# Sobel and log-exp layers on one core: statistics of eight chunks of the next image taken in the Sobel phase, four boxed chunks instead of two

**Trace summary.** How to read it: one execution, slowest core, us unless ns; L and a number is a source line. 1 busy time by engine, 2 the same in 40 slices (tenths; PEclk the granted TensorE clock), 3 DMA queues, 4 the chain that set the end, 5 groups by cost and what they waited for, 6 DMA issues and landing times.

```text
span 3841.4 us, 40590 instructions
## 1 busy us (share of the span) xinstructions
PE 3480.9 (91%) x7808; PEld 1404.5 (37%) x7808; DVE 3574.1 (93%) x4576; ACT 3321.1 (86%) x3745; POOL 2132.4 (56%) x1032
## 2 busy tenths in 40 slices
PE   4989989899898998989989799898998989899898
PEld 1424334243343433434334243343433334333343
DVE  8989999999999999999999899999999989899995
ACT  3988979899798997989979799798997979979798
POOL 3646556465564655547455465554645546455463
PEclk9999999999999999999999999999999999999999
DMA  5072270823608045090550905509064180632704
GB/s 222 0 294 111 110 296 1 322 82 145 261 12 355 38 187 218 12 372 21 204 202 23 361 21 200 205 23 382 0 238 167 59 347 0 256 149 79 283 0 175
DMA packets 87247, 618.01 MB, mean 161 GB/s; under 512 B 9664, under 2 KB 12096, under 8 KB 12096
## 3 DMA queue, kind: packets, MB, share of 16 engines
q1 hardware_dynamic: 87232, 617.88, 41.0%
HBM read 270.76 MB, written 268.44 MB: 140 GB/s over the span
## 4 chain that ended last, share of the span: by engine, by line
DVE 48%; issue 16%; DMA 16%; ACT 8%; PE 7%; DVEq 4%; SPq 1%; ACTq 0%
DVE box L341 14%; DVE image L371 12%; DMA out<-image 12%; DVE work L360 6%; DVE psum L366 6%; DMA image<-x 4%; DVE bn L294 4%; PE psum L630 4%; DVE image L424 3%; DVE work L356 1%; PE psum L620 1%; ACT work L544 1%; ACT psum L504 1%; ACT pair_sum L544 1%; ACT psum L548 1%
## 5 line engine op out<-in xcount | busy, mean ns | idle before, releaser
L243 POOL TENSOR_TENSOR pair_sum<-image 128x1024 f32 (+1 forms) x512 | 1561.4, 3050 | 998.8 <-DVE work L360 484.1
L593 PE MATMUL psum<-box,plus 128*128 128x512 f32 x2048 | 1098.8, 618 | 0.6 <-DVE box L341 0.6
L603 PE MATMUL psum<-box,minus 128*128 128x512 f32 x1792 | 915.4, 592 | 0.0
L424 DVE TENSOR_TENSOR image<-psum,image 128x1024 f32 (+1 forms) x512 | 618.3, 1210 | 103.4 <-ACT psum L548 103.4
L500 ACT ACTIVATE work<-work 128x1024 f32<-128x1024 f32 x512 | 540.9, 1057 | 190.7 <-DVE work L360 126.8
L371 DVE SCALAR_TENSOR_TENSOR image<-psum,bias_sb,image 128x1024 f32 (+1 forms) x512 | 651.4, 1272 | 21.2 <-ACT psum L509 21.2
L341 DVE TENSOR_TENSOR box<-pair_sum 128x1028 f32<-128x1028 f32 x512 | 623.1, 1217 | 7.4 <-ACT pair_sum L493 7.4
L360 DVE TENSOR_TENSOR work<-box 128x1024 f32<-128x1024 f32 x384 | 595.5, 1551 | 0.0
L509 ACT ACTIVATE psum<-psum,eps_sobel,sx 128x1024 f32<-128x1024 f32 x512 | 591.1, 1154 | 0.0
L548 ACT ACTIVATE psum<-psum 128x1024 f32<-128x1024 f32 x512 | 516.2, 1008 | 63.8 <-PE psum L630 46.7
L514 ACT ACTIVATE psum<-image,sx 128x1024 f32 (+1 forms) x512 | 566.5, 1107 | 3.1 <-DVE image L371 3.1
(11 more groups left out here) (63 smaller groups left out, 2245.3 us busy)
## 6 DMA issues: line engine op xcount, KB each, us to landing
out<-image SPq DMA_DIRECT2D x256, 1024.0 KB, 9.0
image<-x SPq DMA_DIRECT2D x165, 1024.0 KB, 8.2
late<-x SPq DMA_DIRECT2D x30, 2048.0 KB, 9.8
image<-late SPq DMA_DIRECT2D x60, 1024.0 KB
image<-x SPq DMA_DIRECT2D x8, 2048.0 KB, 11.1
box<-x SPq DMA_DIRECT2D x15, 1024.0 KB, 4.8
image<-box SPq DMA_DIRECT2D x15, 1024.0 KB, 7.3
image<-x SPq DMA_DIRECT2D x32, 64.0 KB, 2.6
```

The costliest lines, as they stand in the source:

```text
L243: nc.gpsimd.tensor_tensor(pair_sum[:, u, :, 1:W + 1], rows3(k), rows3(k, ahead=1), ALU.add).then_inc(pairs_done, 1)
L424: v.tensor_tensor(rows(k), psum[z][:], rows(k), ALU.add).then_inc(final, 1)
L593: nc.tensor.matmul(dst, plus[:], box[:, r:r + BROWS, 1:W + 1], start=True, stop=False)
L603: i = nc.tensor.matmul(dst, minus[:], box[:, r - 1:r - 1 + BROWS, 0:W], start=False, stop=True)
```

**Old kernel.**

| what | value |
|---|---|
| time, median of 3 runs | 3851.35 us (3826.15 to 3860.42) |
| the profiled execution's own time | 3843.19 us |
| span of its profile | 3841.4 us |
| granted TensorE clock, mean share of full speed | 0.978 |
| TensorE busy | 3480.9 us, 91% |
| VectorE busy | 3574.1 us, 93% |
| ScalarE busy | 3321.1 us, 86% |
| GpSimd busy | 2132.4 us, 56% |
| hardware DMA queue | 617.88 MB, 41.0% of 16 engines |

**Computes.**

```python
def _gn(v, G=32, eps=1e-5):            # mean and variance over a group of 2 channels, whole image
    ...
    return ((g - m) / jnp.sqrt(s + eps)).reshape(v.shape)

def _L0_conv_ref(x):                   # depthwise Sobel, zero padding
    ...
    return jnp.sqrt(gx * gx + gy * gy + EPS)

def _L1_conv_ref(x, exp_param, bias):
    xr = jax.nn.relu(x) + 0.1
    logx = jnp.log(xr)
    return jnp.exp(jnp.einsum('bihw,ij->bjhw', logx, E)) + bias

def reference(x, L1_conv_exp_param, L1_conv_bias):   # x: 16 x 64 x 256 x 256, float32
    x = x + _L0_conv_ref(_gn(x))
    x = x + _L1_conv_ref(_gn(x), L1_conv_exp_param, L1_conv_bias)
    return x
```

**Change tried.** In the Sobel phase of image n, chunks 12 to 19 of image n+1 are loaded into `late`, and their statistics are taken there, one `bn_stats` in each of the steps 8 to 23. Then `late` is loaded with chunks 24 to 31 as before. Four chunks (20 to 23) instead of two go into `box` and are copied out by two transfers instead of one. In the output phase statistics are taken of 24 chunks instead of 32: 8 of `late`, 4 of `box`, and chunks 0 to 11 where they lie in the image. Chunks 12 to 19 are loaded into the image again there, without statistics. GpSimd's loops over pairs are unrolled, and it waits for all chunk loads ahead of row sum 11.

```diff
--- before.py
+++ after.py
@@ -29,15 +29,16 @@
     LATE = 8
     RING = 4
     EARLY = CH - LATE
-    BOXED = EARLY - 2
-    LAG = LATE + 2
+    BOXED = EARLY - RING
+    FRONT = BOXED - LATE
+    LAG = LATE + RING
     LN_BUFS = 4
     FILL = 4
     FLT_MAX = 3.4028234e38
 
     WARM_A, WARM_Y, WARM_B = 2, 5, 3
     assert 2 * C == P and HALF % (2 * ROWS) == 0 and BANK % W == 0 and EARLY % 4 == 0 and LATE % GROUP == 0
-    assert (CH - LAG - 2) % 4 == 0 and BN == 2
+    assert FRONT % 4 == 0 and LAG + FRONT + 2 <= CH and BN == 2
 
     with ExitStack() as ctx:
         def sb(name, shape):
@@ -89,13 +90,14 @@
         mix_zero = sem("mix_zero")
         halo_in = sem("halo_in")
         chunk_in = [sem("chunk_in0"), sem("chunk_in1")]
+        stage_loaded = sem("stage_loaded")
         late_loaded = sem("late_loaded")
         late_in = sem("late_in")
         boxed_loaded = sem("boxed_loaded")
         boxed_in = sem("boxed_in")
         chunk_out = [sem("chunk_out0"), sem("chunk_out1")]
         FIRST_IN = [(EARLY // GROUP + 1) // 2 * 16, EARLY // GROUP // 2 * 16]
-        PAIR_IN = [EARLY // 4 * 16, (EARLY // 4 - 1) * 16]
+        PAIR_IN = BOXED // 4 * 16
         PAIR_OUT = CH // 4 * 16
         bn_done = sem("bn_done")
         x_stat = sem("x_stat")
@@ -192,12 +194,15 @@
 
                 sp.wait_ge(late_in, n * LATE_IN + LATE_IN)
                 for g in range(LATE // GROUP):
+                    load(n + 1, (FRONT + g * GROUP) // 2, late[:, g * GROUP * N:(g + 1) * GROUP * N], GROUP // 2, stage_loaded)
+                sp.wait_ge(bn_done, n * CH + CH + LATE)
+                for g in range(LATE // GROUP):
                     load(n + 1, (EARLY + g * GROUP) // 2, late[:, g * GROUP * N:(g + 1) * GROUP * N], GROUP // 2, late_loaded)
                 sp.wait_ge(pairs_done, n * CH + CH)
                 halos(n + 1)
                 sp.wait_ge(q_ready, n * CH + CH)
                 sp.wait_ge(p_ready, n * CH + CH)
-                load(n + 1, BOXED // 2, box_flat[:, 0:2 * N], 1, boxed_loaded)
+                load(n + 1, BOXED // 2, box_flat[:, 0:RING * N], RING // 2, boxed_loaded)
                 store(n, 0, 0)
                 store(n, 1, 1)
 
@@ -205,18 +210,19 @@
 
                     stored(n, quad, v)
 
-                    sp.wait_ge(chunk_in[v], n * PAIR_IN[v] + (16 * quad + FIRST_IN[v]))
+                    sp.wait_ge(chunk_in[v], n * PAIR_IN + (16 * quad + FIRST_IN[v]))
                     load(n + 1, pair, place(2 * pair, 2), 1, chunk_in[v])
                     store(n, pair + 2, v)
 
-                with sp.Fori(0, EARLY // 4 - 1) as t:
+                with sp.Fori(0, BOXED // 4) as t:
                     for v in range(2):
                         replace(2 * t + v, t, v)
-                replace(EARLY // 2 - 2, EARLY // 4 - 1, 0)
-                stored(n, EARLY // 4 - 1, 1)
-                sp.wait_ge(boxed_loaded, n * 16 + 16)
-                sp.dma_start(place(BOXED, 2), box_flat[:, 0:2 * N]).then_inc(boxed_in, 16)
-                store(n, EARLY // 2 + 1, 1)
+                for v in range(2):
+                    stored(n, BOXED // 4, v)
+                    if v == 0:
+                        sp.wait_ge(boxed_loaded, n * 16 + 16)
+                    sp.dma_start(place(BOXED + 2 * v, 2), box_flat[:, 2 * v * N:(2 * v + 2) * N]).then_inc(boxed_in, 16)
+                    store(n, EARLY // 2 + v, v)
                 for pair in range(EARLY // 2, PAIRS):
                     stored(n, pair // 2, pair % 2)
                     sp.wait_ge(late_loaded, n * LATE_LOADED + LATE_LOADED)
@@ -238,7 +244,7 @@
                 nc.gpsimd.memset(t[:], v).then_inc(const_set, 1)
 
             def pair_rows(n, k, u):
-                if not (isinstance(k, int) and k < 2):
+                if k >= 2:
                     pool.wait_ge(p_ready, n * CH + k - 1)
                 nc.gpsimd.tensor_tensor(pair_sum[:, u, :, 1:W + 1], rows3(k), rows3(k, ahead=1),
                                         ALU.add).then_inc(pairs_done, 1)
@@ -256,16 +262,18 @@
                     clamp(n, k)
 
             def rest_of_pairs(n):
-                with pool.Fori(0, EARLY // 2 - 2) as t:
-                    for u in range(2):
-                        pair_rows(n, 2 * t + 2 + u, u)
+                for k in range(2, FRONT - 1):
+                    pair_rows(n, k, k % 2)
+                for v in range(2):
+                    pool.wait_ge(chunk_in[v], n * PAIR_IN + FIRST_IN[v])
+                for k in range(FRONT - 1, EARLY - 2):
+                    pair_rows(n, k, k % 2)
                 pair_rows(n, EARLY - 2, 0)
+
                 pool.wait_ge(late_in, n * LATE_IN + LATE_IN)
                 pair_rows(n, EARLY - 1, 1)
-                with pool.Fori(0, LATE // 2 - 1) as t:
-                    for u in range(2):
-                        pair_rows(n, 2 * t + EARLY + u, u)
-                pair_rows(n, CH - 2, 0)
+                for k in range(EARLY, CH - 1):
+                    pair_rows(n, k, k % 2)
                 pool.wait_ge(padded, n * PADS + PADS)
                 pool.wait_ge(halo_in, n * 32 + 32)
                 pair_rows(n, CH - 1, 1)
@@ -277,7 +285,7 @@
                 rest_of_pairs(n)
                 clamps(n)
 
-                pool.wait_ge(bn_done, n * CH + CH + LAG + 3)
+                pool.wait_ge(bn_done, n * CH + CH + LATE + LAG + 3)
                 pool.wait_ge(mixed, n * CH + CH - 1)
                 pair_rows(n + 1, 0, 0)
                 pool.wait_ge(mixed, n * CH + CH)
@@ -371,7 +379,15 @@
                 v.scalar_tensor_tensor(out=rows(k), in0=psum[z][:], scalar=bias_sb[:, 0:1], in1=rows(k), op0=ALU.add,
                                        op1=ALU.add, accum_out=y_sum[:, bass.ds(k, 1)]).then_inc(y_ready, 1)
 
-            def phase_a(n):
+            def phase_a(n, more):
+                def stage_stats(i, odd):
+                    if more:
+                        if not odd:
+                            dve.wait_ge(stage_loaded, n * LATE_LOADED + LATE_LOADED)
+                        i = v.bn_stats(bn[:, bass.ds(FRONT * (BN * STAT) + i * STAT, STAT)], late[:, bass.ds(i * BANK, BANK)])
+                        if odd:
+                            i.then_inc(bn_done, 1)
+
                 for k in range(4):
                     if k > 0:
                         p_difference(n, k - 1, k - 1)
@@ -389,9 +405,15 @@
                     add_root(n, k - 3, (j + 1) % 4)
                     add_squares(n, k - 1, (j + 3) % 4)
 
-                with dve.Fori(0, CH // 4 - 1) as t:
+                for j in range(4):
+                    step(4 + j, j)
+                with dve.Fori(0, LATE // 2) as t:
                     for j in range(4):
-                        step(4 * t + 4 + j, j)
+                        step(4 * t + 8 + j, j)
+                        stage_stats(4 * t + j, j % 2)
+                with dve.Fori(2 + LATE // 2, CH // 4) as t:
+                    for j in range(4):
+                        step(4 * t + j, j)
                 p_difference(n, CH - 1, 3)
                 add_root(n, CH - 3, 1)
                 add_squares(n, CH - 1, 3)
@@ -447,22 +469,21 @@
                 def early_stats(k, quad, v, odd):
                     if more:
                         if not odd:
-                            dve.wait_ge(chunk_in[v], n * PAIR_IN[v] + (16 * quad + FIRST_IN[v] + 16))
+                            dve.wait_ge(chunk_in[v], n * PAIR_IN + (16 * quad + FIRST_IN[v] + 16))
                         chunk_stats(k, image, k * N + W)
 
-                with dve.Fori(0, (CH - LAG - 2) // 4) as t:
+                with dve.Fori(0, FRONT // 4) as t:
                     for j in range(4):
                         add_exp(n, 4 * t + j + LAG, (j + LAG) % 4)
                         early_stats(4 * t + j, t, j // 2, j % 2)
-                add_exp(n, CH - 2, (CH - 2) % 4)
-                for k in range(CH - 2 - LAG, CH - LAG):
-                    early_stats(k, k // 4, k // 2 % 2, k % 2)
+                for k in range(LAG + FRONT, CH):
+                    add_exp(n, k, k % 4)
+                    if more and k == CH - 3:
+                        x_aggregate(n + 1)
+                    if more and k == CH - 2:
+                        x_group(n + 1)
                 if more:
-                    x_aggregate(n + 1)
-                add_exp(n, CH - 1, (CH - 1) % 4)
-                if more:
-                    x_group(n + 1)
-                    dve.wait_ge(boxed_in, n * 16 + 16)
+                    dve.wait_ge(boxed_in, n * 32 + 32)
 
             for first, signal, landed, step in first_loads():
                 dve.wait_ge(signal, landed + step)
@@ -472,9 +493,9 @@
             x_aggregate(0)
             x_group(0)
             with dve.Fori(0, IMAGES - 1) as n:
-                phase_a(n)
+                phase_a(n, True)
                 phase_b(n, True)
-            phase_a(IMAGES - 1)
+            phase_a(IMAGES - 1, False)
             phase_b(IMAGES - 1, False)
 
```

**Forecast.** It took VectorE to bound the Sobel phase and full DMA engines the output phase. Sobel growth of 3.8 us less 3.0 gained made +0.8 us in each of 15 images, about +12 on 3851: 3864 us, range 3825 to 3952.

**Effect.** The kernel now needs 1.6% more time.

The changed kernel takes 3895.95 us (median of 4 runs, 3886.9 to 3912.41); the kernel before takes 3850.94 us beside it. The ratio is 1.0157, 95% interval 1.0115 to 1.0198: slower by 1.6% (by the two medians alone 1.2%: 45 us, 3 us in each of the 15 transitions from one image to the next). The profiled execution took 3888.89 us, its span is 3887.1 us.

The account below looks back on a forecast made before the run.

Parts of the forecast that it names:

- Sobel phase: 16 statistics last 9.6 us but cost 3.8: Sobel phase: 16 bn_stats add 9.6 us, but L368 gets 0.36 us back per step, 5.8 us; growth 3.8 us.
- The copy out of the box buffer sets the start of the next image: Image transition: the next first box needs this copy, issued at 2176.99 and landing 7.3 us later, at 2184.3.
- At most 3.3 us gained at the other end: End of output phase: the gate opens near 2183.4 instead of the box at 2186.67, gaining 3.3 us at most.
- a slot of the queue that is 0.9 us shorter: DMA queue, output phase: two copies replace one load and one copy, a slot about 0.9 us shorter.
- 0.3 us lost at the start of the next image: Next image's first products: early warm matmuls no longer touch them, so 3.0 us gained is likelier than 3.3.
- The other side: Output phase: DMA queue drains earlier, gate opens 6 us sooner, -40 us, 3811 us; faster by over 1% given 0.13.

**Why the forecast's direction and mechanism were right and its size too small.**

The forecast was 3864 us, slower by 12 us; measured was 3896, slower by 45 us. That lies in the stated range, but in the class slower by over 1%, which was given 0.33; within 1% was given 0.54. The main cause of the measured outcome: the change moves statistics out of the output phase, whose end the DMA queue sets as soon as they are gone, into Sobel steps in which VectorE never waits. There each image costs 3.7 us more. In the output phase the adds of an image are done 8.4 us sooner, but 6.2 us of that go into a new wait for the copy of the box buffer, and 1.6 us more are lost in the first steps of the next image, where TensorE's clock is low for longer. With that wait taken away and the same bytes moved, the kernel took 3772.5 us, 1.9% less than the kernel before (it copies from another buffer, so four chunks of each image hold wrong data: it prices the wait and is no kernel to use).

- *Sobel phase: 16 statistics last 9.6 us but cost 3.8.* Right: 3.7 us. VectorE's difference of boxes takes 1.57 us when it starts while GpSimd's sum of rows still runs, and 1.20 us when a `bn_stats`, 0.60 us from its start to the next one's, stands ahead of it. With the staged statistics left out the kernel took 3846.3 us, 50 less. With the two of a chunk in one step and none in the next it took 3938.1 us, 42 more, because half of the steps then hid nothing.
- *The copy out of the box buffer sets the start of the next image.* Right: VectorE waited 115.6 us for it in the trace, 7.7 a transition, where the kernel before had waited for pads and for the loads ahead of its last statistics. The same edit that frees the changed kernel of this wait leaves the kernel before at 1.0015 of its time: there it was no gate.
- *At most 3.3 us gained at the other end: 2.4 us between the landing of the copy and the first box, and a slot of the queue that is 0.9 us shorter.* This term was too large. On the mean of the 15 transitions the gain was 2.2 us, from 79.6 to 77.3 us between the first add and the next image's first box. Before, 2.7 us lay between landing and box; 0.6 us of it stay in the changed kernel, which the sum put at nothing. No row shows the 0.9 us either: the copy landed 76.8 us after the first add before and after. With landings from 71 to 81 us within one execution, one profile of each kernel can't tell 0 from 0.9, and that the very transition read came out at 3.3 us (83.08 to 79.79) is luck of the queue. By these means the term makes 15 x 1.1 = 16 us.
- *0.3 us lost at the start of the next image.* This failed too, and by more: 1.6 us, from 6.51 to 8.11, which makes 15 x 1.3 = 20 us. What costs the time is TensorE's clock. In the kernel whose first box does not wait for the copy, the same instructions between the first box and the first sum of squares took 7.75 us at a granted clock of 0.78 and 6.06 us at 1.00. In this stretch the clock was 0.73 to 0.93 in the kernel before, whose warm matmuls run up to the first product, and 0.62 to 0.71 in the changed one, where TensorE rests for 5 to 15 us first. Why the clock is low in one transition and not in another stays open: in the kernel without the wait TensorE rested 2.75 us in all 15, and the clock was low in 12 of them.
- *The other side: the queue drains earlier once the adds run ahead.* It did not, on the mean: the adds ended at 69.6 us after the first in every transition, and the copy landed at 76.8 us, as before. The time of this way, 3811 us, lay outside the forecast's own range, which began at 3825.

The spans of the two profiles differ by 46 us, 34 more than the forecast 12. Of these the smaller gain makes 16 and the slower start of the next image 20, less 2 in the Sobel phase (3.7 instead of 3.8).

The Trainium skill has a rule that fits the first point, in "SBUF — State Buffer", section "SBUF: two separate sides": VectorE instructions with two SBUF inputs and GpSimd instructions that read SBUF lock one shared pair of ports, and the one that comes second blocks until the other is through. By that rule, the trace agrees: the difference and the box, which read SBUF twice, give way or are given way to (the difference that starts 0.49 us ahead of the end of a sum takes 0.36 us longer); the adds from PSUM and `bn_stats`, which read SBUF once at most, keep their times (1.27 us, 0.68 us) beside a running sum.

What stays open, besides the clock, is why the DMA queue works off the same transfers faster for some images than for others of one execution: in the changed kernel, where the queue sets it, the stretch from first add to first box is 71.7 us in one transition and 81.7 us in another.

**What to carry to other kernels.**

Before work is moved out of a phase, find what ends that phase once the present wait is gone: here the next transfer in the queue landed only 2.7 us before it was needed, and an 8.4 us gain came to 2.2. Work that goes into a saturated engine is priced by the pitch of the steps, not by its own duration: it is cheaper where it stands ahead of an instruction that waits for another engine, and each such wait hides it once. When a queue sets the pace, read it on all iterations and not on one: the same copy landed 71 us after the first add for one image and 81 us for another.

**What the runs showed of the hardware.**

GpSimd's sum of 128x1024 takes 2.33 us when VectorE runs almost only instructions on single columns or on PSUM, and 3.07 to 3.28 us in the Sobel steps. The first row is of the kernel whose first box is not held by the copy, two sums in 4.66 us at the end of the output phase; the second of the changed kernel, in a Sobel step:

```profile
976.02 4.66 POOL L252 TENSOR_TENSOR pair_sum<-image 128x1024 f32<-128x1024 f32 x2 [5.46 <-PE psum L654]
```

```profile
2071.29 3.21 POOL L249 TENSOR_TENSOR pair_sum<-image 128x1024 f32<-128x1024 f32 x1 [1.46 <-DVE work L368]
```

The second sum begins while VectorE's box (2071.07, 1.21 us) is under way: 0.99 us of it are left, and the sum takes 0.88 us longer than 2.33. Behind this sum stands a `bn_stats`, and the next difference loses nothing (1.20 us). In steps without one the end of the sum makes VectorE's difference lose 0.36 us: there the two engines pay each other's waits.
